# Attention and feed-forward on one core: both feed-forward quarters of a group side by side, seven of ten sine products on POOL

**Trace summary.** The page is one execution under the profiler, slowest core; times in us unless marked ns, Lnnn a source line. Parts: engine busy times, 40 slices in busy tenths (PEclk is TensorE's granted clock), DMA queues, the critical chain, the costliest instruction groups (busy, mean ns, idle before and its releaser), DMA issues.

```text
span 684.0 us, 13464 instructions
## 1 busy us (share of the span) xinstructions
PE 644.8 (94%) x3872; PEld 353.5 (52%) x3872; DVE 611.7 (89%) x1510; ACT 515.0 (75%) x1319; POOL 465.9 (68%) x372
## 2 busy tenths in 40 slices
PE   2778999999999999999999999999999999999996
PEld 2243655646464464656546465554645555454642
DVE  6979998788999989698999989789999989979997
ACT  3699975869778796679769696687967878678861
POOL 1999838586686857768585975759658695668600
PEclk9999999999999999999999999999999999999999
DMA  9748674755858346664767546465786555236634
GB/s 329 223 137 195 123 164 100 145 125 124 195 123 197 90 97 166 116 164 102 185 143 172 140 93 154 102 158 113 155 161 164 113 127 109 55 70 155 140 70 146
DMA packets 155159, 96.41 MB, mean 141 GB/s; under 512 B 122832, under 2 KB 123088, under 8 KB 155088
## 3 DMA queue, kind: packets, MB, share of 16 engines
q1 hardware_dynamic: 154944, 95.49, 59.9%
q10 hardware_dynamic: 144, 0.07, 0.1%
HBM read 43.10 MB, written 2.10 MB: 66 GB/s over the span
## 4 chain that ended last, share of the span: by engine, by line
PE 55%; DVE 24%; issue 7%; ACT 5%; POOL 4%; DMA 3%; SPq 1%; POOLq 0%; DVEq 0%; ACTq 0%
DVE part L1645 7%; PE ps_proj L2393 6%; PE ps_proj L2394 6%; PE ps_o L2486 5%; PE ps_o L2488 5%; PE ps_o L2487 5%; DVE prob L1694 4%; PE ps_o L2434 3%; PE ps_o L2436 3%; PE ps_o L2435 3%; DMA rope_sin<-part 2%; PE ps_proj L2374 2%; PE ps_proj L2376 2%; PE ps_proj L2375 2%; PE ps_s L2374 2%
## 5 line engine op out<-in xcount | busy, mean ns | idle before, releaser
L1645 DVE SCALAR_TENSOR_TENSOR part<-ps_proj,q_scale,part 128x512 f32<-128x512 f32 x192 | 143.0, 745 | 8.9 <-ACT part L909 3.6
L596 POOL TENSOR_TENSOR rot<-part,const 128x512 f32<-128x512 f32 x80 | 107.7, 1347 | 52.0 <-DVE part L1645 51.7
L612 POOL TENSOR_TENSOR rot<-rot,rope_sin 128x512 f32<-128x512 f32 x80 | 108.9, 1365 | 32.4 <-DVE rope_sin L1653 29.3
L2393 PE MATMUL ps_proj<-xnT_hi,wq_code 128*128 128x512 f16 x256 | 97.5, 381 | 9.8 <-DVE part L1645 5.2
L1694 DVE SCALAR_TENSOR_TENSOR prob<-ps_s,rowinv,prob 128x128 f16<-128x128 f32 (+1 forms) x256 | 92.0, 407 | 9.0 <-ACT prob L957 9.0
L2486 PE MATMUL ps_o<-wb_hi,aT_hi 128*128 128x512 f16 x256 | 97.2, 380 | 3.0 <-DVE aT_lo L1704 0.9
L2394 PE MATMUL ps_proj<-xnT_lo,wq_code 128*128 128x512 f16 x256 | 97.0, 379 | 0.0
L2488 PE MATMUL ps_o<-wb_hi,aT_lo 128*128 128x512 f16 x256 | 97.0, 379 | 0.0
L2487 PE MATMUL ps_o<-wb_lo,aT_hi 128*128 128x512 f16 x256 | 97.0, 379 | 0.0
L624 POOL TENSOR_TENSOR qT_lo<-rot,qT_hi 128x512 f16<-128x512 f32 x64 | 77.6, 1214 | 21.7 <-ACT qT_hi L923 21.6
L909 ACT ACTIVATE part<-ps_proj,q_scale 128x512 f32<-128x512 f32 x64 | 44.5, 695 | 40.6 <-PE ps_proj L2394 40.3
(11 more groups left out here) (110 smaller groups left out, 1744.4 us busy)
## 6 DMA issues: line engine op xcount, KB each, us to landing
code_ring<-codes SPq DMA_DIRECT2D x80, 256.0 KB, 3.4
rope_sin<-part SPq DMA_DIRECT2D x160, 128.0 KB, 2.4
w_stage<-w SPq DMA_DIRECT2D x32, 256.0 KB, 3.3
scale_buf<-scales SPq DMA_DIRECT2D x32, 256.0 KB, 4.2
yacc<-x SPq DMA_DIRECT2D x4, 512.0 KB, 5.1
pT<-prob SPq DMA_TRANSPOSE x64, 3.8
scale_buf<-x SPq DMA_DIRECT2D x1, 1024.0 KB, 6.6
b_stage<-x SPq DMA_DIRECT2D x1, 1024.0 KB, 5.3
```

Of the source, the lines that this page charges most:

```text
L596: nc.gpsimd.tensor_tensor(rot[:, n % SLOTS, :], part[:, n % SLOTS, :], cos_t, ALU.mult).then_inc(cos_done, 1)
L612: nc.gpsimd.tensor_tensor(rot[:, n % SLOTS, :], rot[:, n % SLOTS, :], rope_sin[:, n % SLOTS, :], ALU.add).then_inc(rope_done, 1)
L1645: nc.vector.scalar_tensor_tensor(out=part[:, n % SLOTS, :], in0=ps_proj[k % 2][:, :], scalar=scale, in1=part[:, n % SLOTS, :], op0=ALU.mul ...
L2393: nc.tensor.matmul(ps_proj[k % 2][:, :], w, xnT_hi[:, k, tokens], start=True, stop=False)
```

**Old kernel.**

| | before |
|---|---|
| time, median of 3 runs | 686.38 us |
| profiled execution, its own time | 685.82 us |
| its span | 684.0 us |
| PE (TensorE) busy | 644.8 us, 94% |
| DVE (VectorE) busy | 611.7 us, 89% |
| ACT (ScalarE) busy | 515.0 us, 75% |
| POOL busy | 465.9 us, 68% |
| granted TensorE clock, mean | 1.0 |
| chain that ended last | PE 55%, DVE 24%, issue 7%, ACT 5%, POOL 4%, DMA 3% |

**Task.**

```python
x = L0_attn_hidden_states
xn = _layernorm(x, axis=-1)
# attention: w = (codes - 8) * scales, one scale for 128 rows and a column
q, k, v = xn @ dequant(q), xn @ dequant(k), xn @ dequant(v)
q, k = _rope(q), _rope(k)          # re = xe*cos - xo*sin, ro = xo*cos + xe*sin
attn = softmax(q @ k.T * HD ** (-0.5) + causal_mask)
s = (attn @ v) @ dequant(o)
# feed-forward, F = 2048
h = jax.nn.gelu(xn @ inter_w + inter_b, approximate=True)
g = _silu(h @ output_w + output_b)
x = x + s * g
```

**Modification.** In `FILLS` the quarter F1 moves from the end of a group to just behind F0, and K1 moves ahead of F0. Both quarters' `ffn1` and GELU of a group follow one another, so ScalarE runs its GELUs of a group in one stretch and its exponentials in another. `SINES_ON_POOL` holds seven tiles of a group in place of five. The lists of all engines are written anew around this: other places for loads of weights, splits, projections, `ffn2` and `project_o`. No operation is added or removed, and no shape changes. In the last group `ffn1(7, 1, ...)`, which stood among the last attention steps, stands early in the group.

```diff
-FILLS = ["K0", "Q0", "Q1", "V0", "Q2", "Q3", "F0", "K1", "Q4", "Q5", "V1", "Q6", "Q7", "F1"]
+FILLS = ["K0", "Q0", "Q1", "V0", "Q2", "Q3", "K1", "F0", "F1", "Q4", "Q5", "V1", "Q6", "Q7"]
...
-SINES_ON_POOL = ["K0", "Q1", "Q3", "Q4", "Q6"]
+SINES_ON_POOL = ["K0", "Q0", "Q2", "Q3", "Q4", "Q5", "Q7"]
@@ ScalarE, a middle group @@
-                gelu(turn - 1, 0, 0)
-                prob_hi(turn - 1, 0, 1)
-                h_split_hi(turn - 1, 0, 0)
-                aT_split_hi(turn - 2, 3, 1)
-                gelu(turn - 1, 0, 1)
...
+                gelu(turn - 1, 0, 0)
+                read_k(turn)
+                rot_hi(turn - 1, "Q2")
                 prob_hi(turn - 1, 0, 0)
+                h_split_hi(turn - 1, 0, 0)
+                gelu(turn - 1, 0, 1)
+                aT_split_hi(turn - 2, 3, 1)
...
+                gelu(turn - 1, 1, 0)
+                rot_hi(turn - 1, "K1")
+                gelu(turn - 1, 1, 1)
                 exps(turn - 1, 0, 2)
...
-                gelu(turn - 1, 1, 0)
-                h_split_hi(turn - 1, 1, 0)
-                gelu(turn - 1, 1, 1)
@@ TensorE, a middle group @@
+                project(turn - 1, "K1", 3)
+                ffn1(turn - 1, 0, 0, 0)
                 ffn2(turn - 2, 1, 1, 0)
...
                 ffn1(turn - 1, 0, 0, 1)
                 ffn1(turn - 1, 0, 1, 0)
+                ffn2(turn - 2, 1, 1, 1)
                 attend(turn - 2, 3, 1)
                 ffn1(turn - 1, 0, 1, 1)
+                ffn1(turn - 1, 1, 0, 0)
+                ffn1(turn - 1, 1, 0, 1)
                 scores(turn - 1, 0, 2)
...
+                ffn1(turn - 1, 1, 1, 0)
+                ffn1(turn - 1, 1, 1, 1)
                 scores(turn - 1, 0, 3)
                 scores(turn - 1, 1, 0)
@@ TensorE, the last group @@
+            ffn1(7, 1, 1, 0)
+            ffn1(7, 1, 1, 1)
+            project(7, "Q4", 0)
...
             project_o(7, 2, 0, 0)
             project_o(7, 2, 0, 1)
-            ffn1(7, 1, 1, 1)
```

More of the change, by code:

```diff
@@ L414, in _ @@
             transpose_prob(0, 2, 1)
+            swap(1, "Q1")
             load_codes(2, 1)
+            transpose_prob(0, 3, 0)
+            swap(1, "Q2")
             load_codes(2, 2)
-            swap(1, "Q0")
-            transpose_prob(0, 3, 0)
-            swap(1, "Q1")
+            load_w1(1, 0)
+            swap(1, "Q3")
             load_codes(2, 3)
[L421 to L426, removed]
+            swap(1, "K1")
@@ new lines, in _ @@
+            load_w1(1, 1)
+            transpose_prob(0, 3, 1)
+            load_codes(2, 4)
+            load_codes(2, 5)
+            load_codes(2, 6)
+            transpose_v(1, 0)
+            load_codes(2, 7)
+            transpose_prob(1, 0, 0)
+            load_codes(2, 8)
+            transpose_prob(1, 0, 1)
+            swap(1, "Q4")
+            transpose_prob(1, 1, 0)
+            swap(1, "Q5")
+            load_codes(2, 9)
+            swap(1, "Q6")
+            transpose_prob(1, 1, 1)
@@ new lines, in _ @@
+            swap(1, "Q7")
+            load_w1(1, 2)
+            transpose_v(1, 1)
+            transpose_prob(1, 2, 0)
+            swap(2, "K0")
+            swap(2, "Q0")
+            transpose_prob(1, 2, 1)
+            load_codes(3, 0)
+            swap(2, "Q1")
+            load_w1(1, 3)
+            load_codes(3, 1)
+            transpose_prob(1, 3, 0)
+            swap(2, "Q2")
+            load_codes(3, 2)
+            load_w2(2, 0)
+            load_w2(2, 1)
+            swap(2, "Q3")
@@ L427, in _ @@
+            load_codes(3, 3)
+            transpose_prob(1, 3, 1)
+            swap(2, "K1")
+            for turn in range(3, 6):
                 load_w2(turn - 1, 2)
-                load_w2(turn - 1, 3)
-                transpose_v(turn - 1, 0)
-                transpose_prob(turn - 1, 0, 0)
+                load_w1(turn - 1, 1)
                 load_codes(turn, 4)
                 load_codes(turn, 5)
-                swap(turn - 1, "K1")
+                load_codes(turn, 6)
+                transpose_v(turn - 1, 0)
+                load_codes(turn, 7)
+                transpose_prob(turn - 1, 0, 0)
+                load_codes(turn, 8)
+                load_w2(turn - 1, 3)
@@ L717, in _ @@
+                rope_cos(turn - 1, "Q3")
+                rope_sin_product(turn - 1, "Q2")
+                rope_sum(turn - 1, "Q2")
+                rope_sin_product(turn - 1, "Q3")
+                rope_cos(turn - 1, "K1")
+                scale_b(turn - 1, 2)
+                scale_b(turn - 1, 3)
+                rope_sum(turn - 1, "Q3")
+                rot_lo(turn - 1, "Q2")
+                v_split_lo(turn - 1, 0)
                 rot_lo(turn - 1, "Q3")
-                scale_b(turn - 1, 3)
+                rope_sum(turn - 1, "K1")
@@ L1032, in _ @@
+            split_hi_w1(-1, 2)
             xT_hi(0, 5)
-            first_partial(0, "Q1")
-            split_hi_w1(-1, 2)
             v_first_partial(0, 0)
+            read_b(0, 1)
+            split_hi_w1(-1, 3)
+            first_partial(0, "Q2")
+            xT_hi(0, 6)
             rot_hi(0, "K0")
-            first_partial(0, "Q2")
+            split_hi_b(0, 1)
+            first_partial(0, "Q3")
+            xT_hi(0, 7)
+            read_b(0, 2)
+            rot_hi(0, "Q0")
             v_split_hi(0, 0)
-            rot_hi(0, "Q0")
@@ L1078, in _ @@
+            prob_hi(0, 1, 1)
+            exps(0, 1, 3)
+            first_partial(0, "Q7")
+            split_hi_w2(0, 1)
+            rot_hi(0, "Q4")
+            aT_split_hi(0, 0, 1)
+            prob_hi(0, 1, 2)
             read_b(1, 0)
+            rot_hi(0, "Q5")
+            split_hi_w2(0, 2)
+            read_q(1, 0)
             read_v(1)
-            split_hi_w2(0, 2)
-            aT_split_hi(0, 0, 1)
             v_split_hi(0, 1)
-            prob_hi(0, 1, 0)
-            first_partial(0, "Q7")
+            first_partial(1, "K0")
@@ L1131, in _ @@
+            first_partial(1, "K1")
+            read_b(1, 3)
+            exps(1, 0, 0)
+            prob_hi(0, 3, 2)
             v_split_hi(1, 0)
-            prob_hi(0, 3, 2)
+            exps(1, 0, 1)
             prob_hi(0, 3, 3)
-            rot_hi(1, "Q0")
-            rot_hi(1, "Q1")
-            first_partial(1, "Q3")
-            exps(1, 0, 0)
-            exps(1, 0, 1)
-            read_b(1, 3)
+            gelu(1, 0, 0)
+            read_k(2)
+            rot_hi(1, "Q2")
+            prob_hi(1, 0, 0)
@@ L1161, in _ @@
+            v_first_partial(1, 1)
             split_hi_b(1, 3)
-            exps(1, 1, 1)
             aT_split_hi(1, 0, 1)
-            prob_hi(1, 1, 0)
-            h_split_hi(1, 0, 1)
-            prob_hi(1, 1, 1)
+            split_hi_w1(1, 0)
+            exps(1, 1, 3)
+            first_partial(1, "Q6")
+            prob_hi(1, 1, 2)
+            rot_hi(1, "Q4")
+            prob_hi(1, 1, 3)
+            first_partial(1, "Q7")
             read_b(2, 0)
-            v_first_partial(1, 1)
-            rot_hi(1, "K1")
+            aT_split_hi(1, 1, 0)
@@ L1220, in _ @@
-            for turn in range(3, 6):
-                first_partial(turn - 1, "Q2")
-                v_split_hi(turn - 1, 0)
-                split_hi_w1(turn - 2, 3)
-                prob_hi(turn - 2, 3, 2)
-                rot_hi(turn - 1, "Q0")
-                prob_hi(turn - 2, 3, 3)
-                rot_hi(turn - 1, "Q1")
-                first_partial(turn - 1, "Q3")
-                split_hi_w2(turn - 1, 0)
-                exps(turn - 1, 0, 0)
-                aT_split_hi(turn - 2, 3, 0)
+            first_partial(2, "Q3")
@@ L1232, in _ @@
+            rot_hi(2, "Q1")
+            first_partial(2, "K1")
+            for turn in range(3, 7):
+                aT_split_hi(turn - 2, 3, 0)
+                prob_hi(turn - 2, 3, 2)
+                read_b(turn - 1, 3)
+                prob_hi(turn - 2, 3, 3)
+                exps(turn - 1, 0, 0)
+                split_hi_w2(turn - 1, 0)
+                v_split_hi(turn - 1, 0)
                 exps(turn - 1, 0, 1)
-                read_b(turn - 1, 3)
                 split_hi_w2(turn - 1, 1)
+                gelu(turn - 1, 0, 0)
+                read_k(turn)
+                rot_hi(turn - 1, "Q2")
@@ L1417, in _ @@
+            prob_hi(5, 3, 2)
+            read_b(6, 3)
+            prob_hi(5, 3, 3)
+            exps(6, 0, 0)
+            split_hi_w2(6, 0)
+            v_split_hi(6, 0)
             exps(6, 0, 1)
-            read_b(6, 3)
             split_hi_w2(6, 1)
+            gelu(6, 0, 0)
+            rot_hi(6, "Q2")
             prob_hi(6, 0, 0)
-            rot_hi(6, "Q2")
-            gelu(6, 0, 0)
+            h_split_hi(6, 0, 0)
+            gelu(6, 0, 1)
+            aT_split_hi(5, 3, 1)
             prob_hi(6, 0, 1)
-            h_split_hi(6, 0, 0)
@@ L1449, in _ @@
-            v_first_partial(6, 1)
-            rot_hi(6, "K1")
-            read_b(7, 0)
-            rot_hi(6, "Q4")
-            first_partial(6, "Q6")
-            exps(6, 1, 2)
+            exps(6, 1, 2)
```

(236 more changed lines are left out.)

1834 lines of the change are left out of this document (788 added, 1046 removed).

**Outcome.** The kernel now needs 0.64% more time.

The kernel after the change takes 691.28 us (median of 7 runs, 690.5 to 692.25) beside 686.69 us before on the same chip: ratio 1.0064, 95% interval 1.0045 to 1.0084. It is slower by 0.6%, where a gain to 679 us was forecast. The profiled execution took 690.99 us with a span of 689.2 us, at a mean granted clock of 0.999.

The account below looks back on a forecast made before the run. TensorE was taken to bound the kernel, busy 81.31 of 82 us amid the groups. The sum was written 686.4 - 8 (groups) + 1 (first group) + 1 (tail) = 678.4, so about 679 us, range 669 to 689.

Parts of the forecast that it names:

- the tail loses its late feed-forward matmuls as filler, 1 us: At the kernel's end: late feed-forward matmuls no longer fill the tail, a cost of 1 us.
- 8 us come back amid the groups: Over eight groups: less work on ScalarE and VectorE, for which TensorE waits, gives 1.0 us a group, 8 us.
- the waits hidden in busy time: Amid the groups: TensorE's busy time hides short waits, as matmul ends are modelled; these give the gain beyond visible idle.
- Table loads: ScalarE, eight groups: one pair of 1.283 us loads less in each, 20.5 us, part of it on the path.
- a Gelu load in the chain of waits, at 321.67 us: ScalarE at 321.67 us: a Gelu table load in the chain, taken to show part of the 20.5 us is on the path.
- Sine products: VectorE loses 16 of 40 products at 922 ns, 14.8 us; POOL gains 16 at 1318 ns, 21.1 us.
- POOL was said to have room: Amid the groups: POOL, busy 57.60 of 82 us, can take more sine products; no room between 17 and 34 us.
- 1 us at the start, as POOL is saturated in the first group: First group: two more sine products on a saturated POOL cost 2.6 us at most, taken as 1.
- The counter-case: Each of eight groups: both quarters in a row crowd projections, VectorE's hand-back stalls TensorE 0.7 us more, 692 us; slower 0.23.

**Why the prediction was wrong.**

The forecast was 679 us: about 1 us a group from ScalarE's fewer table loads and VectorE's fewer sine products, less 1 us at the start and 1 us at the end. The time was 691.28 us beside 686.69 us before. The sum itself has a slip: 686.4 - 8 + 1 + 1 is 680.4, not 678.4, so the two costs that were named never entered it.

**The main cause of the loss is the order of the last group's lists.** With the groups as changed and only the last group's lists in the old order the kernel took 686.87 us (0.9997 of the kernel before); the old kernel with only the new last group took 694.28 us, 1.0116 of it. In the new order VectorE falls behind early in the last group: from 595 to 627 us it is busy 22.16 us in place of 26.73 us. Then it is full and POOL nearly so (22.55 and 21.01 of 23 us from 627 to 650 us), and TensorE waits 1.7 us for VectorE's parts and 1.4 us for POOL's. From 627 us to the end VectorE has 55.0 us of work in place of 50.2 us. The kernel, level with the old one when TensorE has begun 37/40 of its columns, ends 5.2 us later.

The longest idle piece of VectorE, 4.22 us, is a wait for scores that stand behind the `ffn1` of the first quarter, F0. It ends at 608.87 us, and F1's first matmul begins at 609.65 us. With F1 alone put back late in the last group the wait is as long, 4.21 us, and the time is 693.9 us. So "F1 early" is not what empties VectorE there. In the old order parts of K1 and Q4 follow those scores and keep VectorE at work; the new one has filled K1 before. In the middle groups TensorE stays full across the two quarters (80.55 of 82 us after).

**The step "the tail loses its late feed-forward matmuls as filler, 1 us" was sized wrong, and its mechanism covers a part at most.** The last group's order costs 4.4 us in the changed kernel (691.28 - 686.87) and 7.2 us when the last group alone is changed. The forecast looked for idle time of TensorE at the very end. The runs show the engines behind TensorE falling back before the tail begins: from 627 us on, VectorE has 4.8 us and POOL 4.5 us more to do than in the old kernel.

**The step "8 us come back amid the groups" failed wholly.** The changed groups with the old last group gave 686.87 us, so they gain nothing (0.9977 to 1.0017 of before). From 100 to 592 us TensorE was idle only 7.4 us in the old kernel, and still 6.5 us in the new one; 8 us is more than all of that, and the waits hidden in busy time that were to give the rest showed in no run. The two prices were measured apart.

- *Table loads.* The forecast took a Gelu load in the chain of waits, at 321.67 us, as a sign that part of the loads is on the path. With Exp in place of Gelu in the old kernel all 36 loads of the feed-forward part went, 46 us of ScalarE's work, and the time was 685.69 us, 0.9987 of the old (0.9961 to 1.0012). So standing in that chain was no sign of a price. The Trainium skill, page "ScalarE: Activation LUTs", section "What ACT_TABLE_LOAD costs", gives 1283 ns for a load, as this trace has, and about 1380 ns for a drain with it; here no such drain is seen, as a load begins 0.02 us behind the activation before it and the GELU starts as it ends:

```profile
321.02 0.63 ACT L923 ACTIVATE qT_hi<-rot 128x512 f16<-128x512 f32 x1 [0.31 <-POOL rot L612]
321.67 1.28 ACT L978 ACT_TABLE_LOAD   x1
322.96 0.84 ACT L978 ACTIVATE h_full<-ps_proj,b_col 128x256 f32<-128x256 f32 x2
```

The rule of the same page of the Trainium skill, section "Rules for kernel authors", to group functions by table set was followed, and bought no time here.

- *Sine products.* VectorE's relief is real but small: cutting its products of two tiles a group to one column, with none more on POOL, took 8.0 us off VectorE's sine products and gave 684.13 us, 3.0 us less than before on that chip. POOL was said to have room, and its busy share says so, 57.60 of 82 us. But with the two products moved to POOL in the old order the kernel took 690.63 us, 4.0 us more than before, so POOL's part is an estimated 7 us (4.0 + 3.0). The scores wait for the last of POOL's steps on each tile: TensorE's waits for POOL's low halves rise from 1.0 to 3.3 us, those of its weight loads from 7.2 to 13.7 us. In the last group alone the move is not the loss: with the groups as changed and the last group's lists in the old order, the time was 1.0012 of before with it (0.9994 to 1.0029) and 0.9997 without.

The step "1 us at the start, as POOL is saturated in the first group" did not come in that form: from 17 to 34 us POOL is busy 14.26 us after in place of 16.57 us, and TensorE 13.60 us in place of 12.98 us. What the start cost, single traces do not tell.

**The counter-case was seen, but not as the loss.** It said that projections crowd the rest of a group and VectorE hands banks back late, for 692 us. That this is near 691.28 us is luck. From 100 to 600 us TensorE's longest waits were, before and then after (total, times, longest):

```profile
PE ps_pv L2467 <- issue: 2.4, 3, 1.0
PE ps_s L2374 <- POOL qT_lo L624: 0.8, 2, 0.6
PE ps_o L2486 <- DVE aT_lo L1704: 0.8, 3, 0.3
PE ps_proj L2393 <- DVE part L1645: 0.5, 2, 0.2
PE ps_proj L2393 <- DVE vT L1664: 0.5, 2, 0.2
PE ps_proj L2405 <- DVE part L1645: 0.5, 1, 0.5
PE ps_o L2434 <- DVE hT_lo L1741: 0.4, 1, 0.4
```

```profile
PE ps_proj L2334 <- DVE vT L1616: 2.5, 6, 0.4
PE ps_proj L2334 <- DVE part L1597: 1.8, 7, 0.3
PE ps_s L2315 <- POOL qT_lo L661: 1.2, 3, 0.4
PE ps_pv L2408 <- issue: 0.4, 1, 0.4
```

The waits for projection banks rise from 1.5 to 4.3 us in these rows, while those ahead of the attention's output (`ps_pv`, `aT_lo`) fall from 3.2 to 0.4 us. Each list adds up to 5.9 us; the groups stay even.

**What was right:** TensorE is full amid the groups (81.31 of 82 us before, 80.55 us after). The 16 products went as counted, and 17 loads where 16 were counted.

**What stays open:** which part of the last group's order weighs most. F1's place, K1's place and the order of VectorE's own list were changed together, and only all of them together were put back. F1 alone put back gave 693.9 us, with a new wait of 2.52 us of TensorE for an `add_y` whose place on VectorE no longer fitted. So F1's early place is not shown as the cause by itself.

**What to carry to other kernels.**

Treat the last round as a case of its own. An order that costs nothing amid the groups cost 4.4 to 7.2 us in the last one, where no next group's work follows. To find such a place, compare two traces at equal progress of the busiest engine, and count the work that the other engines still have there. Before blaming the call that was moved, see whether the wait begins before that call runs: here the longest one did.

An operation in the chain of waits has a price only if the lists can use the time: taking all loads out of the old order gave no difference that could be told, while putting a pair a group into the new one cost 13.4 us. A low busy share is no proof of room when the operation lies between two waits, as POOL's steps do between the swap and the scores.

**What the runs showed of the hardware that was not expected.**

The same sine product takes 1020 ns on VectorE after the change on average, in place of 922 ns, on the same shapes, while POOL is busier (483.6 us in place of 465.9 us); the medians are 842 and 807 ns, and the shortest 680 and 673 ns. The runs do not show what lengthens it. Cut to one column, the product still takes 397 ns on average. A table load of 1283 ns stands in the timeline 0.02 us behind the instruction before it, and the next one starts as it ends.
